# Reordering products, vector operations and activations within one step of a GRU recurrence

## The diff under test

No product, vector operation or activation is added or taken away; their order within a step is another, and the two state writes `keep` did together are now two functions. On ACT the tanh of half 0 goes ahead of the r sigmoid of half 1. On DVE `with_input(0)` goes ahead of the r sum of half 1, the z sum of half 1 ahead of `update(0)`, and `reset(1)` behind it. On PE the weight products go by gate, half of the outputs and half of the state; gate n of half 1 is the last to be finished instead of gate z of half 1, and the products with the second half of the state wait for its part 0 and part 1 separately.

```diff
@@ -347,8 +347,8 @@
                     t = t0 + l
                     gate(r_sum, r, s_rsum, s_r, 0, t)
                     gate(z_sum, z, s_zsum, s_z, 0, t)
+                    candidate(0, t)
                     gate(r_sum, r, s_rsum, s_r, 1, t)
-                    candidate(0, t)
                     gate(z_sum, z, s_zsum, s_z, 1, t)
                     candidate(1, t)
                     expert_first(t, l)
@@ -430,10 +430,12 @@
                     nc.vector.scalar_tensor_tensor(new[a][:], z[a][:], 1.0, cand[a][:], ALU.subtract, ALU.mult)\
                       .then_inc(s_new[a], 1)
 
-                def keep(a):
+                def first_half(a):
 
                     dve.wait_ge(s_new[a], t + 1)
                     nc.vector.tensor_tensor(h16[:, half(a), 0, :], zh[a][:], new[a][:], ALU.subtract).then_inc(s_hhi[a], 1)
+
+                def whole(a):
                     nc.vector.tensor_tensor(h32[a][:], zh[a][:], new[a][:], ALU.subtract).then_inc(s_h[a], 1)
 
                 def rest(a):
@@ -444,18 +446,20 @@
                 total(0, 0, r_sum, s_rsum)
                 total(1, 0, z_sum, s_zsum)
                 reset(0)
+                with_input(0)
                 total(0, 1, r_sum, s_rsum)
-                with_input(0)
                 kept_part(0)
+                total(1, 1, z_sum, s_zsum)
+                update(0)
                 reset(1)
-                update(0)
-                total(1, 1, z_sum, s_zsum)
+                first_half(0)
                 with_input(1)
-                keep(0)
+                whole(0)
+                rest(0)
                 kept_part(1)
-                rest(0)
                 update(1)
-                keep(1)
+                first_half(1)
+                whole(1)
                 rest(1)
 
             dve.wait_ge(s_id, 4)
@@ -498,39 +502,54 @@
                     return slice(g * D + c * P, g * D + (c + 1) * P)
 
 
-                def lo_product(g, c, k):
-                    pe.matmul(gate_view(g, c // HC)[:, c % HC, 0, :], w_lo[:, k, cols(g, c)], h16[:, k, 0, :], start=False, stop=False,
-                              skip_group_check=True)
-
-                def hi_product(g, c, k, last):
-                    return pe.matmul(gate_view(g, c // HC)[:, c % HC, :, :], w_hi[:, k, cols(g, c)], h16[:, k, :, :], start=False,
-                                     stop=last, skip_group_check=True)
-
-
-
-                LATE = [(1, c) for c in range(HC, KC)]
-                EARLY = [(g, c) for c in range(KC) for g in ORDER if (g, c) not in LATE]
+                def add_lo(g, a, k0):
+                    for c in range(HC):
+                        for k in range(k0, k0 + HC):
+                            pe.matmul(gate_view(g, a)[:, c, 0, :], w_lo[:, k, cols(g, a * HC + c)], h16[:, k, 0, :],
+                                      start=False, stop=False, skip_group_check=True)
+
+                def add_hi(g, a, k0, last=False):
+                    for c in range(HC):
+                        for k in range(k0, k0 + HC):
+                            mm = pe.matmul(gate_view(g, a)[:, c, :, :], w_hi[:, k, cols(g, a * HC + c)], h16[:, k, :, :],
+                                           start=False, stop=last and k == k0 + HC - 1, skip_group_check=True)
+                    if last:
+                        mm.then_inc(s_gate[g][a], 1)
+
+                R, Z, N = range(GATES)
                 if not first:
                     pe.wait_ge(s_hhi[0], t)
-                for g, c in EARLY:
-                    for k in range(HC):
-                        lo_product(g, c, k)
+                add_lo(R, 1, 0)
+                add_lo(N, 1, 0)
+                add_lo(N, 0, 0)
+                add_lo(R, 0, 0)
+                add_lo(Z, 0, 0)
                 if not first:
                     pe.wait_ge(s_hlo[0], t)
-                for g, c in EARLY:
-                    for k in range(HC):
-                        hi_product(g, c, k, False)
+                add_hi(N, 0, 0)
+                add_hi(Z, 0, 0)
+                add_hi(R, 0, 0)
+                if not first:
+                    pe.wait_ge(s_hhi[1], t)
+                add_lo(Z, 0, HC)
+                add_lo(N, 0, HC)
+                add_lo(R, 0, HC)
                 if not first:
                     pe.wait_ge(s_hlo[1], t)
-                for a in range(2):
-                    for g in ORDER:
-                        for c in range(a * HC, (a + 1) * HC):
-                            for k in range(0 if (g, c) in LATE else HC, KC):
-                                lo_product(g, c, k)
-                                mm = hi_product(g, c, k, k == KC - 1)
-                        mm.then_inc(s_gate[g][a], 1)
-
-            ORDER = (0, 2, 1)
+                add_hi(R, 0, HC, True)
+                add_hi(Z, 0, HC, True)
+                add_hi(R, 1, 0)
+                add_hi(N, 0, HC, True)
+                add_lo(R, 1, HC)
+                add_hi(R, 1, HC, True)
+                add_lo(Z, 1, 0)
+                add_hi(Z, 1, 0)
+                add_lo(Z, 1, HC)
+                add_hi(Z, 1, HC, True)
+                add_hi(N, 1, 0)
+                add_lo(N, 1, HC)
+                add_hi(N, 1, HC, True)
+
             step(0, True)
             step(1, False)
             with pe.Fori(1, T // 2) as i:
```

## What the kernel has to compute

```python
def cell(h, x):                       # h: 8 x 512, 256 steps
    gi = x @ W_ih + b_ih
    gh = h @ W_hh + b_hh
    i_r, i_z, i_n = jnp.split(gi, 3, axis=-1)
    h_r, h_z, h_n = jnp.split(gh, 3, axis=-1)
    r = jax.nn.sigmoid(i_r + h_r)
    z = jax.nn.sigmoid(i_z + h_z)
    n = jnp.tanh(i_n + r * h_n)
    h_new = (1.0 - z) * n + z * h
    return (h_new, h_new)
```

## The kernel as it stood

| | before |
|---|---|
| median of 3 executions | 2972.92 us (2970.41 to 2973.86) |
| the profiled execution: own time, span | 2976.54 us, 2974.8 us |
| PE busy in the span | 2694.2 us (91%) |
| DVE, ACT busy in the span | 1584.1 us (53%), 1146.5 us (39%) |
| window 446 to 669 us (recurrence): PE, DVE, ACT, POOL busy | 216.64, 158.02, 102.89, 103.37 us of 223.00 |
| granted PE clock in that window | 0.50 |

### One profiled run, no edit

The page is one execution under the profiler, slowest core; times in us unless marked ns, Lnnn a source line. Parts: engine busy times, 40 slices in busy tenths (PEclk is TensorE's granted clock), DMA queues, the critical chain, the costliest instruction groups (busy, mean ns, idle before and its releaser), DMA issues. The chain is left out here.

```text
span 2974.8 us, 102408 instructions
## 1 busy us (share of the span) xinstructions
PE 2694.2 (91%) x37928; PEld 2053.2 (69%) x37929; DVE 1584.1 (53%) x6674; ACT 1146.5 (39%) x3371; POOL 929.7 (31%) x2015
## 2 busy tenths in 40 slices
PE   6999999999999789989749999998889899999875
PEld 3489999999999766666513333332879799999875
DVE  4367777777777554445366766674272233333322
ACT  3244444444444344444315666666212111111110
POOL 0044444444444432332231221210007133334322
PEclk9955555555555699999969999999789899999987
DMA  3133434333333322222143443340400356566786
GB/s 142 43 136 135 144 134 151 135 143 143 135 143 135 108 77 72 65 58 75 34 89 64 83 86 75 69 81 18 177 15 22 140 145 142 140 190 141 230 306 163
DMA packets 114993, 341.02 MB, mean 115 GB/s; under 512 B 22177, under 2 KB 52641, under 8 KB 107121
## 3 DMA queue, kind: packets, MB, share of 16 engines
q1 hardware_dynamic: 94064, 291.60, 30.7%
q0 software_dynamic: 19744, 41.50, 7.5%
q10 hardware_dynamic: 1056, 6.29, 0.5%
HBM read 207.50 MB, written 135.23 MB: 115 GB/s over the span
## 5 line engine op out<-in xcount | busy, mean ns | idle before, releaser
L1478 DVE TENSOR_REDUCE neg_max<-c_s 128x1 f32<-128x512 f32 x512 | 317.5, 682 | 131.1 <-PE c_s L1546 130.2
L1422 ACT ACTIVATE w_stage<-c_t 128x512 f32<-128x512 f32 x512 | 281.2, 597 | 163.0 <-PE c_t L1555 158.2
L506 PE MATMUL ps_n<-h,w_hi 128*128 128x16 f16 x4096 | 331.6, 174 | 0.7 <-issue 0.7
L502 PE MATMUL ps_r<-h,w_lo 128*128 128x8 f16 x4096 | 332.0, 169 | 0.0
L502 PE MATMUL ps_n<-h,w_lo 128*128 128x8 f16 x4096 | 326.8, 168 | 0.0
L506 PE MATMUL ps_z<-h,w_hi 128*128 128x16 f16 x4096 | 317.9, 174 | 0.0
L506 PE MATMUL ps_r<-h,w_hi 128*128 128x16 f16 x4096 | 314.3, 174 | 0.0
L502 PE MATMUL ps_z<-h,w_lo 128*128 128x8 f16 x4096 | 313.1, 168 | 0.0
L502 PEld LDWEIGHTS ps_r<-h,w_lo 128*128 128x128 f16 x4096 | 262.8, 105 | 2.6
L506 PEld LDWEIGHTS ps_n<-h,w_hi 128*128 128x128 f16 x4096 | 262.7, 104 | 0.7 <-issue 0.7
L502 PEld LDWEIGHTS ps_n<-h,w_lo 128*128 128x128 f16 x4096 | 262.8, 104 | 0.0
(11 more groups left out here) (311 smaller groups left out, 6924.9 us busy)
## 6 DMA issues: line engine op xcount, KB each, us to landing
ring<-w_split SPq DMA_DIRECT2D x36, 2176.0 KB, 12.1
wi_hi<-w_all SPq DMA_DIRECT2D x64, 612.0 KB, 3.8
w_split<-wi_lo SPq DMA_DIRECT2D x64, 612.0 KB, 3.1
w_split<-wi_hi SPq DMA_DIRECT2D x64, 612.0 KB, 3.3
q_st<-q_parts SPq DMA_DIRECT2D x128, 128.0 KB, 2.9
q_parts<-parts SPq DMA_DIRECT2D x32, 192.0 KB, 2.7
q_st<-q_parts SPq DMA_DIRECT2D x32, 192.0 KB, 3.1
q_parts<-parts SPq DMA_DIRECT2D x16, 384.0 KB, 2.6
```

The source lines that it names most:

```text
L502: pe.matmul(gate_view(g, c // HC)[:, c % HC, 0, :], w_lo[:, k, cols(g, c)], h16[:, k, 0, :], start=False, stop=False, skip_group_check=True)
L506: return pe.matmul(gate_view(g, c // HC)[:, c % HC, :, :], w_hi[:, k, cols(g, c)], h16[:, k, :, :], start=False, stop=last, skip_group_che ...
L1422: nc.scalar.activation(probs[4 * (k % 2) + i][:], ps_t[i % 2][:], ACT.Exp).then_inc(s_exp, 1)
L1478: nc.vector.tensor_reduce(neg_max[l % 2][:, i:i + 1], ps_s[RING[i]][:], AX_X, ALU.max, negate=True)\
```

## Forecast, written ahead of the run

The prediction took a loop between PE and the other engines as the bound: 0.02 to 0.08 us saved per step, times 256 steps, make 5 to 20 us, giving 2966 us, 2940 to 2990 in 8 of 10 cases.

## Measured

New time over old: 1.0036, so close to no change.

The change made the kernel slower by a third of a per cent: 2982.6 us (2978.24 to 2987.03) against 2972.45 us (2966.66 to 2977.25) in 12 runs of each, ratio 1.0036 with a 95% interval of 1.0028 to 1.0044. That is 10.1 us. The forecast was 2966 us.

What follows compares the result with a forecast made beforehand.

Steps and rivals of the forecast that it cites:

- The frame: Recurrence step of about 3.34 us: only 0.78 us between steps' products can shrink; 2.56 us are 96 products without stall.
- The late reset: Between steps on VectorE: half 1's multiplication of gate n by r starts at X+0.44 us instead of X+0.11.
- the state write of half 0: Between steps on VectorE: half 0's new state is written at X+0.54 us, before X+0.56; products resume at X+0.76.
- the last term of the gap: At the next step's start on PE: half 1's identity product of gate n ends level with products resuming at X+0.76.
- the mid-step wait: Mid-step on PE: half 1's part 0 arrives at about X+1.66 us, wanted at X+1.62; can give a little back.
- the 0.02 us that it claimed: Saving per step in the time between two steps' products; up to 0.08 us if pre_n comes sooner.
- The forecast's upside: Before half 0's tanh: pre_n stays near X-0.24 or comes up to 0.07 us sooner, saving up to 0.08 us a step.
- The way that the forecast named for the other side: Late reset pushes identity products and half 1's chain; PE stalls 0.06 us more per step, 2988 us; slower overall 0.30.

## Afterwards

### Why the prediction was wrong

The main cause of the 10 us: on ScalarE the r sigmoid of half 1 was put behind the tanh of half 0, and on VectorE its r sum behind the operation that feeds that tanh. The multiplication of gate n by r in half 1 (the reset) thereby moved from 0.11 to 0.44 us behind X, the start of a step's last weight product. TensorE waits for what comes of that reset at two places. The next step's identity products of half 1 need it, and they stand ahead of all weight products in TensorE's queue; so the weight products resume 0.82 us behind X instead of 0.78. And half 1's own state comes of it: its part 0 was written 1.01 us behind the reset, and the 33rd product, the first to need it, started 0.24 us behind that write, at X+1.69. The step grew by 0.039 us, 256 times. With those two moves undone and the rest of the change kept, the kernel took 2960.35 us, ratio 0.9951 (0.9934 to 0.9967): the late r chain costs 22 us, and the rest of the change brings 12 us.

Point by point:

- The frame held in its lengths. The forecast took only the 0.78 us between two steps' products as open, and the other 2.56 us as 96 products at 26.5 ns, with no stall. The remainder is 2.56 us before and after, but not for the same reason: from the first product to the last there are 95 distances, 2.52 us. In the kernel before, 0.03 us more lie behind the first two products (601.87 to 601.95 us); in the kernel after, 0.04 us more lie at the wait for half 1's state.
- The late reset was foreseen and well sized: X+0.44 us forecast, X+0.44 measured. So was the state write of half 0: X+0.54 in both.
- The first step that failed is the last term of the gap: "The identity product of n half 1, now waiting for that late reset, ends at the same place", that is, products at X+0.76 in both ways. The path over the identities is longer. From the reset to the first identity product it took 0.25 us, to the second another 0.09, to the first weight product another 0.04: 0.38 us from X+0.44 make X+0.82. Only the 0.22 us from the state write to a product had been added up, while the other path was put level without a sum. With the two identity products moved behind 16 weight products, the same state write at X+0.54 was followed by a product at X+0.76, as the forecast had it; that shows the identities to be what held the first product.
- The second is the mid-step wait. The forecast had half 1's state reach TensorE at X+1.66 where it is wanted at X+1.62, said that this "can give a little back", and left it out of its sum. Those 0.04 us are twice the 0.02 us that it claimed. Measured was X+1.69. With the identities out of the way that product still started at X+1.69, and the kernel took 2981.51 us: products that resume 0.06 us sooner do not shorten the step. The two identities cost 0.05 us among the products there, so that run does not part the two effects. But in the five kernels with the new product order and a reset at X+0.35 or later, the product started 1.24 to 1.26 us behind the reset, and the steps differ as the reset does: reset at X+0.35, 3.299 us; at X+0.43 and X+0.44, 3.383 to 3.387 us; at X+0.55, 3.495 us.
- The forecast's upside, pre_n of half 0 up to 0.07 us sooner, didn't come: it stands at X-0.23, where it was X-0.24. It follows its half's reset by 0.29 us in both kernels. The r sum that had stood between them had delayed nothing, so its move bought nothing.
- With the old product order the wait in mid-step is longer: with the new VectorE and ScalarE orders alone the kernel took 3006.2 us, 0.04 us a step of it in the gap and 0.09 us in a wait for half 1's second part.
- The way that the forecast named for the other side (the late reset pushes the identities and half 1's chain, 0.06 us a step more than before, 2988 us) was the right mechanism, somewhat dear (0.039 us measured), but it was given as the exception. That the forecast's 2966 us lie only 17 us from the result is no merit of its sum, which had the sign wrong. The trace of the kernel before had what was needed to price the first hop: the reset at 601.20 us is followed by its identity product 0.25 us later.

```profile
601.45 0.21 PE L495 MATMUL ps_n<-bias_hn,ident_scaled 128*128 128x32 f16 x1
```

Neither engine order is at fault alone. With only the r sum early again the kernel took 2981.55 us, since the sigmoid still stood behind a tanh without its input; with only the sigmoid early again it took 3013.06 us, since it made the tanh wait for the late r sum. The page "PSUM — Partial Sum Buffer" of the Trainium skill, section "Engine vs sequencer instructions", says that ScalarE's and VectorE's queues are strictly first in, first out. The trace of the kernel with only the r sum early agrees: the r sum ended at 603.00 us, and its sigmoid started at 603.37, behind the tanh of 603.24; where nothing stood ahead, the sigmoid of half 0 followed its sum by 0.23 us from start to start (605.54 to 605.77). The same section says that matmuls start in program order while a weight load may overlap them. The held weight products of the kernel after agree with it: the state that they needed had been written by 603.59 us, the identities ahead of them started at 603.58 and 603.67, and the first weight product at 603.71.

### What to carry to other kernels

In a recurrence, follow each chain that ends in the next step's first instruction of the bounding engine, and add up every one of them over that engine's own queue, those through "small" instructions at its head too: the longest sets the time, and two that seem level have to be sized from rows. Then follow the same late input to the next place where that engine waits for what comes of it: here the time gained at the first place was gone at the second. A term that "can give a little back" belongs into the sum with its size. When an operation of one chain is put ahead of another chain's in a first-in, first-out queue, ask whether it can start then; if its input is late, all behind it inherits the delay. Orders on two engines go together: the product order alone cost 0.069 us a step and the other two orders alone 0.128, both together 0.039, and with one chain put right they gained 0.045.

### What the runs showed of the hardware

- From the start of VectorE's write of 0.16 to 0.18 us to the start of the product that waited for it took 0.22 to 0.24 us, at the step's start (601.65 to 601.87 in the kernel before) as in mid-step (604.34 to 604.58 in the kernel after). From a reset of 0.19 us to the waiting identity it took 0.25 us.
- TensorE's small instructions that each have a wait of their own can start further apart than the 0.03 us of the weight products, whether they were held or not. Behind the held identity of gate n the next one started 0.09 us later and the first weight product 0.04 us after it, though both of their inputs had been written. But four identities whose inputs were ready started at 603.03, 603.08, 603.16 and 603.29 us in the kernel after; in the kernel before, four of one step started at 601.11 to 601.19 us, 0.02 to 0.03 us apart, and those of the next step at 604.61, 604.65, 604.74 and 604.86. What sets these distances is not shown.
- VectorE's busy time rose from 158.02 to 165.91 us in a window of 223 us, with fewer instructions in it (1203 to 1188). The instructions themselves hardly took longer: between 200 and 1000 us their durations add up to 774.4 us before and 771.9 us after, while the time covered by them is 567.2 and 595.1 us. They overlap less in the new order. In this kernel only the distances of starts could be trusted.
- The products, of 8 or 16 columns, were 26.5 ns apart at a granted clock of 0.50, in every kernel here.
